# Attention scores computed a second time, with the keys on the partitions

## The chip, the cores and the metric

The kernel runs on the 8 cores of one Trainium2 chip. The work is split by image, four of the 32 images to a core, and every core runs the same program on its own share. The metric is the device time in microseconds of the slowest core. Names used below: PE or TensorE (matmuls, with PEld its weight loads), VectorE (DVE), ScalarE (ACT), GpSimd (POOL), SP (the engine whose queue issues the transfers), SBUF (working memory of 128 partitions), PSUM (the banks that TensorE writes).

## The reference

A fused block: a token stage turns each 64x64 image into 256 tokens of 64 channels, 128 text tokens are appended (384 in all), and then come an attention block, a first expert block, a gated block and a second expert block, each added to the tokens. The change concerns the first attention block, a differential attention: each of 8 heads has two score maps of depth 16, two softmaxes, and a common value of 32 channels.

```
b, n, dim = x.shape                     # 32, 384, 64; x is layer-normed
q, k -> (8 heads, 2 maps, 384, 16); v -> (8 heads, 384, 32)
a = softmax(q k^T / sqrt(16))           # over the keys, both maps
out = (a[map 0] - lambda * a[map 1]) @ v
out = layernorm over the 32 channels of a head, * gamma + beta, * (1 - lambda_init)
out = out * sigmoid(x Wg + bg);  return out @ Wout + bout
```

## The kernel before

The program is three stages with a barrier between them: `tok_stage`, `attention_stage`, `token_stage` (expert and gated blocks), and a store. Every engine has its own instruction list, written out by hand; semaphores order them. No planner is used: the order on each engine is that of the code.

Scores need more precision than bf16, so queries and keys are split into three bf16 parts (high, middle, low) and six pairs of parts are stacked along the contraction: `qe` and `ke` hold 96 rows = 6 pairs x 16, for 16 maps of 384 tokens. To get there, `attention_stage` projects the tokens of the next image (task "qk", 4 matmuls), ScalarE writes the high part, VectorE the rest (L1122), GpSimd splits it in two more parts (`split`, L776 and L778), SP stores the parts to DRAM (L113, four stores of 288 KB) and loads them back, spread over partitions (L120, twelve loads of 192 KB). `qe` and `ke` exist twice and alternate by image: the first pair is `n_qe`, `n_ke`, the second `a_qe`, `a_ke`.

A unit is one tile of 128 queries of one head: 24 units per image, 96 in all. For each unit TensorE multiplies the query tile with all 384 keys for both maps (L840), VectorE takes the negated maximum over the keys (L1053), ScalarE takes the exponential with that as bias and accumulates the row sums (L971), TensorE transposes the 2 x 3 blocks of exponentials (L850), VectorE copies one map's transposes to SBUF (L1081) and ScalarE the other's (L979). For every four units TensorE multiplies values and transposed exponentials, four heads side by side in four strips of 32 output rows (L859), ScalarE copies the result (L984), TensorE turns it back (task "ot", L889), and VectorE scales it by the inverse row sums and subtracts the second map (`mix`, L1104 to L1116).

Small matmuls share one PSUM bank, `misc`, and are handed out by a table from unit number to task: "ht", "qk", "vg" prepare the next image; "ot" is the output of four units; "ft" and "op" finish the image before; "rn", "rl" prepare the routing of the next stage. The head norms (`centre`, `deviations`, `gated`) of the image before run on GpSimd beside the loop, those of the last image partly on VectorE after it.

The loop runs with a small lead:

```
scores(*unit(n, k, u + 2))        # TensorE, step u
transposes(*unit(n, k, u - 1))
outputs(b, kb, v // 4, ...)       # in steps u % 4 in (1, 2)
```

On SP's queue, per image: three stores, three loads, one store, nine loads; they are issued as the parts are ready, about half an image ahead of their use.

## Time and profile before

| | us |
|---|---|
| three runs, median | 571.19 |
| three runs, lowest and highest | 567.08, 571.21 |
| the profiled execution | 567.03 |
| its span on core 1, the slowest | 565.3 |
| cores, shortest to longest span | 558.1 to 565.3 |
| TensorE busy in the span | 447.3 |
| VectorE busy | 334.3 |
| ScalarE busy | 275.6 |
| GpSimd busy | 133.1 |

Times in rows are microseconds from the start of the span unless marked ns. Busy time of TensorE is modelled from pipelined matmuls and includes their ends. A line number names the line of the kernel before that issued an instruction; `out<-in` are tiles, with partitions x elements. In a listing of groups the columns are busy time, mean duration of one in ns, and the idle time of the engine just before them with what ended it.

### The profile page before, as it was taken

What the parts mean: (1) busy time and instruction counts of PE and PEld (TensorE: products, weight loads), DVE (VectorE), ACT (ScalarE), POOL (GpSimd) and SP (SyncE); (2) the same over time, 40 slices, a digit from 0 to 9 for tenths busy, and PEclk for the clock granted to TensorE, in tenths of its full rate; (3) what the DMA queues carried; (4) which work ended last, traced back from release to release, by engine and by line L of the source; (5) the groups of instructions that cost most, each with busy time, mean ns of one, the idle gap of its engine ahead of it and who ended that gap; (6) DMA issues with size and microseconds to landing.
All of it is one profiled execution on the core that took longest, in us unless ns stands there. A gap on an engine that the chain in (4) does not pass through costs nothing. (4 is left out here: it accounts for less than half of the span.)

```text
span 565.3 us, 8466 instructions; the slowest of 8 cores (558.1 to 565.3 us)
## 1 busy us (share of the span) xinstructions
PE 447.3 (79%) x3064; PEld 250.4 (44%) x3064; DVE 334.3 (59%) x670; ACT 275.6 (49%) x708; POOL 133.1 (24%) x103
## 2 busy tenths in 40 slices
PE   1478989761899889989997987378978878689885
PEld 1134434320566556656575765224534433224223
DVE  1434774741787999889888997721545432642341
ACT  1313323320799889968987874044422314342430
POOL 0093070310130137415720282230010010000000
PEclk9978999995699999999999999559667556899997
DMA  8940000196059019602910000000000000000001
GB/s 231 332 141 0 1 2 0 33 151 67 1 120 133 2 44 141 72 1 80 158 17 2 1 3 1 0 2 0 2 0 0 1 0 0 1 1 1 0 0 29
DMA packets 22297, 25.04 MB, mean 44 GB/s; under 512 B 3184, under 2 KB 21616, under 8 KB 21744
## 3 DMA queue, kind: packets, MB, share of 16 engines
q1 hardware_dynamic: 22256, 24.50, 22.3%
q8 instruction: 25, 0.41, 0.3%
q14 instruction: 16, 0.13, 0.1%
HBM read 19.38 MB, written 5.11 MB: 43 GB/s over the span
## 5 line engine op out<-in xcount | busy, mean ns | idle before, releaser
L971 ACT ACTIVATE a_e<-a_s,a_nmx 128x384 f32<-128x384 f32 x192 | 111.5, 595 | 15.3 <-DVE a_nmx L1053 14.9
L1053 DVE TENSOR_REDUCE a_nmx<-a_s 128x2 f32<-128x768 f32 x96 | 91.2, 951 | 10.7 <-PE a_s L840 10.2
L850 PE MATMUL a_t<-w,a_e 128*128 128x128 f32 x576 | 86.5, 282 | 8.5 <-DVE a_dt L1081 7.0
L850 PEld LDWEIGHTS a_t<-w,a_e 128*128 128x128 f32 x576 | 68.1, 144 | 29.4 <-DVE a_dt L1081 11.6
L1719 DVE TENSOR_TENSOR k_gw<-k_gl,k_w 128x768 f32<-128x768 f32 x32 | 30.5, 954 | 48.7 <-PE k_a L1475 38.4
L1664 ACT ACTIVATE k_gl<-k_l 128x768 f32<-128x768 f32 x36 | 29.1, 811 | 50.5 <-PE k_l L1581 50.5
L1081 DVE COPY a_dt<-a_t 128x384 f32<-128x384 f32 x96 | 51.8, 540 | 0.5 <-PE a_t L850 0.3
L979 ACT COPY a_dt<-a_t 128x384 f32<-128x384 f32 x96 | 47.6, 496 | 7.4 <-PE a_t L850 7.3
L840 PE MATMUL a_s<-n_ke,n_qe 96*128 96x384 bf16 x96 | 25.5, 351 | 21.3 <-SPq L764 16.4
L971 ACT ACTIVATION_READ_ACCUMULATOR a_e<-a_s,a_nmx 128x1 f32 x192 | 41.7, 217 | 0.0
L1581 PE MATMUL k_l<-k_hTr,w 64*128 64x384 f32 x144 | 39.6, 610 | 1.6 <-ACT k_r1wTf L1619 1.6
L1475 PE MATMUL k_a<-k_gw,w 128*64 128x384 f32 x128 | 31.3, 575 | 0.0
L840 PE MATMUL a_s<-a_ke,a_qe 96*128 96x384 bf16 x96 | 24.1, 332 | 3.0 <-ACT a_e L971 2.9
L840 PEld LDWEIGHTS a_s<-n_ke,n_qe 96*128 96x128 bf16 x96 | 8.0, 102 | 33.8 <-SPq L764 16.5
L1581 PEld LDWEIGHTS k_l<-k_hTr,w 64*128 64x128 f32 x144 | 13.2, 210 | 20.9 <-ACT k_gl L1664 10.1
L1585 PE MATMUL k_w<-k_r1wTb,k_pick 32*128 32x384 bf16 x32 | 11.9, 371 | 12.5 <-DVE k_gw L1719 11.6
L790 POOL TENSOR_TENSOR a_ro<-a_vo,a_half 128x24 f32<-128x24 f32 (+2 forms) x5 | 17.4, 3487 | 15.7 <-DVE a_vo L1098 15.7
L256 POOL TENSOR_TENSOR t_rr<-t_va,t_half 128x64 f32<-128x64 f32 x2 | 21.1, 10548 | 0.0
L859 PE MATMUL a_av<-a_dt,a_val 128*32 128x128 f32 x576 | 20.9, 281 | 0.0
L859 PE MATMUL a_av<-a_dt,n_val 128*32 128x128 f32 x576 | 20.7, 277 | 0.0
L601 DVE TENSOR_TENSOR t_tb<-t_kv,t_qx 128x512 f32<-128x512 f32 x16 | 11.0, 692 | 16.0 <-PE t_kv L366 16.0
L406 PE MATMUL t_b<-t_p,w 128*128 128x512 f32 x32 | 16.4, 595 | 3.1 <-DVE t_p L629 3.1
(367 smaller groups left out, 784.8 us busy)
## 6 DMA issues: line engine op xcount, KB each, us to landing
n_scratch<-n_parts SPq DMA_DIRECT2D x16, 288.0 KB, 3.5
w<-pack_dram SPq DMA_DIRECT2D x1, 3920.0 KB, 32.2
n_qe<-n_scratch SPq DMA_DIRECT2D x12, 192.0 KB, 7.1
n_ke<-n_scratch SPq DMA_DIRECT2D x12, 192.0 KB, 9.2
a_qe<-n_scratch SPq DMA_DIRECT2D x12, 192.0 KB, 6.0
a_ke<-n_scratch SPq DMA_DIRECT2D x12, 192.0 KB, 7.6
x_r<-x_dram SPq DMA_DIRECT2D x1, 2048.0 KB, 12.3
t_x<-x_dram SPq DMA_DIRECT2D x1, 2048.0 KB, 22.1
```

Of the source, the lines that this page charges most:

```text
L256: pl.tensor_tensor(rr[:, :, :, :].rearrange("p a b c -> p (a b c)"), va[:, :, :, :].rearrange("p a b c -> p (a b c)"), half[:, 0:64], ALU. ...
L840: mm = pe.matmul(s_ps[u % 2][:, m, 0:L], qe[k][:, 2 * hd + m, 128 * ic:128 * ic + 128], ke[k][:, 2 * hd + m, :], start=True, stop=True)
L850: mm = pe.transpose(t_ps[m][:, 128 * j:128 * j + 128], E[u % 3][:, m, 128 * j:128 * j + 128], W("ident"))
L859: mm = pe.matmul(av_ps[32 * q:32 * q + 32, 128 * m:128 * m + 128], val[k][:, j, DV * (4 * (g % 2) + q):DV * (4 * (g % 2) + q + 1)], DT[g % ...
L971: a = act.activation(E[u % 3][:, m, :], s_ps[u % 2][:, m, 0:L], ACT.Exp, bias=nmx[:, u % 4, m:m + 1], accum_out=Z[k][:, u, m:m + 1])
L979: act.copy(DT[(u // 4) % 2][:, 0, u % 4], t_ps[0][:, 0:L].rearrange("p (a b) -> p a b", b=128)).then_inc(s["dt0"], 1)
L1053: v.tensor_reduce(nmx[:, u % 4, :], s_ps[u % 2][:, :, 0:L], AX_X, ALU.max, negate=True).then_inc(s["mx"], 1)
L1081: v.tensor_copy(DT[(u // 4) % 2][:, 1, u % 4], t_ps[1][:, 0:L].rearrange("p (a b) -> p a b", b=128)).then_inc(s["dt1"], 1)
L1475: mm = pe.matmul(a_ps[64 * f:64 * f + 64, 0:L], W("w2", 128 * e + C * f, C), src[:, f, :], start=(e == 0), stop=(e == NE - 1))
L1581: mm = pe.matmul(l_ps[at % 2][:, f, 0:L], Wr("w1", half, F1 * e + 128 * f, 128), hT["r1"][half, n], start=True, stop=True)
L1664: act.activation(gl[tile % 3][:, :, :], l_ps[at % 2][:, :, 0:L], ACT.Gelu).then_inc(s["l_used"], 1)
L1719: v.tensor_tensor(gw[e % 2][:, :, :], gl[(NE * n + e) % 3][:, :, :], w_ps[:, 0:L].unsqueeze(1).broadcast_to([128, 2, L]), ALU.mult).then_i ...
```

## The change

The scores are still computed with the queries on the partitions, but only for the maxima. A second time they are computed transposed, keys on the partitions and 384 queries along the row, from the same `qe` and `ke` with their roles exchanged. The exponentials of those lie as the value matmul needs them, so the transposes and both copies go. The maximum of a query now varies along the row and can't be a bias; it enters the contraction instead: `ke` gets three constant rows of ones and `qe` three rows that hold the negated maximum in three bf16 parts (99 rows). The row sums come from the value matmul: the last of the 32 value channels is replaced by a column of ones, and since the values' weights are centred over each head's 32 channels ahead of time (`centred_values`, in the stage before), the missing channel is the negated sum of the other 31 (`heads_a`), and the head norm needs no mean.

The path of the maxima, per group of six units (two heads, three tiles): VectorE's six maxima; GpSimd's four small operations `split_shift` (128 x 12 elements); TensorE's task "nt", three small matmuls with a bf16 identity; ScalarE's copy to `nT`; SP's copy `shift_rows` of 12 rows to three partitions of `qe`; TensorE's `shifted_scores`. For this the maxima run 14 units ahead (`AHEAD`), so before step 0 there is a lead-in of 14 units, in which the next image's projections are done as well (`PRIMING`). Steps are now in groups of heads, not of query tiles. The value matmul has 384 columns per strip and two heads with two maps in the four strips; "ot" has three transposes per group of six units in place of two per four.

On SP's queue the order is a fixed list: stores, maxima copies and the twelve loads of an image (`loads`) follow one another. The loads of images 2 and 3 wait until the second scores of the image that last used the buffer are done. On GpSimd the splits, the small maxima operations and the head norms are in one fixed list. On VectorE the next image's norm comes before the first maximum.

The diff, cut to its core:

```diff
+KR = 96 + 3
-    front["qe"], front["ke"] = (sb(n, [96, 16, L], BF16) for n in ("qe", "ke"))
+    front["qe"], front["ke"] = (sb(n, [KR, 16, L], BF16) for n in ("qe", "ke"))
...
+                pl.memset(front["ke"][96:KR, :, :], 1.0).then_inc(s["e_ones0"], 1)
...
+                def centred_values():
+                    values = W("avg", 0, INNER, rows=65).rearrange("p (h d) -> p h d", d=DV)
+                    v.wait_ge(s["w_rest"], 16)
+                    v.tensor_reduce(vsum[:, :], values, AX_X, ALU.add).then_inc(s["e_vsum"], 1)
+                    v.wait_ge(s["e_vsum"], 1)
+                    v.tensor_scalar(vneg[:, :], vsum[:, :], -1 / DV, None, ALU.mult).then_inc(s["e_vneg"], 1)
+                    v.wait_ge(s["e_vneg"], 1)
+                    v.tensor_tensor(values, values, vneg[:, :].unsqueeze(2).broadcast_to([65, HEADS, DV]), ALU.add).then_inc(s["e_vcent"], 1)
+                    v.wait_ge(s["e_vcent"], 1)
+                    v.memset(values[0:64, :, DV - 1], 0.0)
+                    v.memset(values[64:65, :, DV - 1], 1.0).then_inc(s["e_vw"], 1)
...
+    AHEAD = 14
+        FRAMES = [
+            {1: ("nt", 1), 4: ("vg", 1, 0), 5: ("vg", 1, 1), 6: ("vg", 1, 2), 7: ("nt", 2), 8: ("ht", 2), 9: ("ot", 0), 10: ("qk", 2, 0),
+             11: ("qk", 2, 1), 13: ("nt", 3), 14: ("qk", 2, 2), 15: ("ot", 1), 16: ("qk", 2, 3), 19: ("nt", 4), 21: ("ot", 2)},
...
+        PRIMING = {2: ("ht", 1), 4: ("qk", 1, 0), 6: ("qk", 1, 1), 8: ("nt", 0), 10: ("qk", 1, 2), 12: ("qk", 1, 3)}
...
+                def shift_rows(g):
+                    sp.wait_ge(s["nT"], g + 1)
+                    sp.dma_start(qe[g // GROUPS % 2][96:KR, Q * (g % GROUPS):Q * (g % GROUPS) + Q, :],
+                                 nT[g % 2][:, :]).then_inc(s["nx"], 16)
...
+                def loads(m):
+                    if m >= 2:
+                        sp.wait_ge(s["st"], 2 * U * (m - 1))
+                    for side in range(2):
+                        load_parts(sp, scratch, qe[m % 2], ke[m % 2], (s["q_dram"], s["k_dram"]), m - 1, s["qe"], side, range(6))
+
+                stores(1, (0,))
+                shift_rows(0)
+                stores(1, (1, 2, 3))
+                shift_rows(1)
+                loads(1)
+                shift_rows(2)
+                sp.wait_ge(s["qe"], 192)
+                stores(2, (0, 1))
+                shift_rows(3)
+                stores(2, (2, 3))
+                shift_rows(4)
+                loads(2)
+                for g in range(5, 9):
+                    shift_rows(g)
+                sp.wait_ge(s["qe"], 384)
+                stores(3, (0, 1, 2, 3))
+                shift_rows(9)
+                loads(3)
+                for g in range(10, ALL_GROUPS):
+                    shift_rows(g)
...
+                def split_shift(g):
...
+                    pl.tensor_tensor(part[:, :, 0, :], shift, nothing, ALU.add).then_inc(s["nhi"], 1)
...
+                    pl.tensor_tensor(nr[:, :, :], shift, part[:, :, 0, :], ALU.subtract).then_inc(s["nrest"], 1)
...
+                    pl.tensor_tensor(part[:, :, 1, :], nr[:, :, :], nothing, ALU.add).then_inc(s["nmid"], 1)
...
+                    pl.tensor_tensor(part[:, :, 2, :], nr[:, :, :], part[:, :, 1, :], ALU.subtract).then_inc(s["nlo"], 1)
...
+                split(2, 3)
+                split_shift(4)
+                split_shift(5)
+                gate_plus_one(0)
+                deviation(3)
+                heads(0, lambda i: split_shift(6 + i))
+                for c in range(4):
+                    split(3, c)
...
+                def shifted_scores(t):
+                    n, g, j, a = unit_of_scores(t)
+                    hd = 2 * (g % GROUPS) + a
+                    if t % ROWS == 0:
+                        pe.wait_ge(s["nx"], 16 * g + 16)
+                    if t == U:
+                        pe.wait_ge(s["ones1"], 1)
                     for m in range(2):
...
+                        if t >= 1:
+                            pe.wait_ge(s["ex"], 2 * t + m - 1)
+                        pe.matmul(st_ps[m][:, 0:L], ke[n % 2][:, 2 * hd + m, 128 * j:128 * j + 128], qe[n % 2][:, 2 * hd + m, :],
+                                  start=True, stop=True).then_inc(s["st"], 1)
+
+                def outputs(g, j):
...
+                    for q in range(Q):
+                        hd = 2 * (g % GROUPS) + q // 2
+                        mm = pe.matmul(av_ps[32 * q:32 * q + 32, 0:L], val[n % 2][:, j, DV * hd:DV * hd + DV], ET[g % 2][:, q, j, :],
+                                       start=(j == 0), stop=(j == NT - 1))
...
+                for t in range(AHEAD):
+                    scores(t)
+                    if t in PRIMING:
+                        run(PRIMING[t])
+                for t in range(LAST + 1):
+                    if t + AHEAD < END:
+                        scores(t + AHEAD)
+                    if t < END:
+                        shifted_scores(t)
+                    if t >= 3 and t % 2 and (t - 3) // ROWS < ALL_GROUPS:
+                        outputs((t - 3) // ROWS, (t - 3) % ROWS // 2)
+                    if t in TASKS:
+                        run(TASKS[t])
...
-                        a = act.activation(E[u % 3][:, m, :], s_ps[u % 2][:, m, 0:L], ACT.Exp, bias=nmx[:, u % 4, m:m + 1],
-                                           accum_out=Z[k][:, u, m:m + 1])
+                        act.wait_ge(s["st"], 2 * t + m + 1)
+                        act.activation(ET[g % 2][:, 2 * a + m, j, :], st_ps[m][:, 0:L], ACT.Exp).then_inc(s["ex"], 1)
...
-                def second_map(n, u):
-                    v.wait_ge(s["t1_ps"], U * n + u + 4)
...
+                for part in range(7):
+                    norm(1, part)
+                maxima(0)
+                maxima(1)
...
+                for t in range(LAST + 2):
+                    n, u = t // U, t % U
+                    old = TASKS.get(t - 1)
+                    if old and (old[0] != "ot" or t <= END):
+                        evac(*old)
+                    if t + AHEAD < END:
+                        maxima(t + AHEAD)
```

## Rows read from the trace of the kernel before

**Rows 1.** The list of cores: span and mean granted TensorE clock.
```profile
core 1: 565.3 us, clock 0.870
```

**Rows 2.** By stretch: length, busy us of PE PEld DVE ACT POOL, clock, DMA share, GB/s.
```profile
200.00:250.00 50.00, 45.81 (x519) 31.81 (x518) 44.25 (x86) 42.93 (x136) 22.80 (x17) 1.00 0.51 73
```

**Rows 3.** Groups by line, 139 to 350 us: busy us, mean ns.
```profile
L971 ACT ACTIVATE a_e<-a_s,a_nmx 128x384 f32<-128x384 f32 x192 | 111.5, 595 | 15.3 <-DVE a_nmx L1053 14.9 <-PE a_t L850 0.2
...
L1053 DVE TENSOR_REDUCE a_nmx<-a_s 128x2 f32<-128x768 f32 x96 | 91.2, 951 | 10.7 <-PE a_s L840 10.2
...
L1081 DVE COPY a_dt<-a_t 128x384 f32<-128x384 f32 x96 | 51.8, 540 | 0.5 <-PE a_t L850 0.3
...
L979 ACT COPY a_dt<-a_t 128x384 f32<-128x384 f32 x96 | 47.6, 496 | 7.4 <-PE a_t L850 7.3
...
L971 ACT ACTIVATION_READ_ACCUMULATOR a_e<-a_s,a_nmx 128x1 f32 x192 | 41.7, 217 | 0.0
...
L1112 DVE TENSOR_TENSOR a_mixed<-a_misc,a_rzl 128x256 f32<-128x256 f32 x23 | 9.8, 425 | 4.6 <-PE a_misc L889 3.9
...
L995 ACT ACTIVATE n_parts<-a_misc 128x384 bf16<-128x384 f32 x12 | 5.9, 492 | 2.8 <-PE a_misc L883 2.4
```

**Rows 4.** Timeline of TensorE: projections, and one unit (start us, us).
```profile
200.21 0.81 PE L883 MATMUL a_misc<-n_hT,w 128*128 128x384 f32 x2
...
318.45 0.49 PE L840 MATMUL a_s<-a_ke,a_qe 96*128 96x384 bf16 x2
...
318.78 0.82 PE L850 MATMUL a_t<-w,a_e 128*128 128x128 f32 x6
...
319.53 0.86 PE L859 MATMUL a_av<-a_dt,a_val 128*32 128x128 f32 x24
```

**Rows 5.** View of the scores' tile: first and last start of their matmuls.
```profile
L840 PE MATMUL a_s<-n_ke,n_qe x96: 323/327/528, 139.0 to 288.8; 96*128 96x384 bf16 x96
...
L840 PE MATMUL a_s<-a_ke,a_qe x96: 323/326/527, 187.7 to 340.8; 96*128 96x384 bf16 x96
```

**Rows 6.** Timeline of TensorE: the last matmuls with the values.
```profile
348.18 1.52 PE L859 MATMUL a_av<-a_dt,a_val 128*32 128x128 f32 x48
```

**Rows 7.** Groups by line, GpSimd, 139 to 350 us.
```profile
L790 POOL TENSOR_TENSOR a_ro<-a_vo,a_half 128x24 f32<-128x24 f32 x3 | 12.5, 4173 | 14.3 <-DVE a_vo L1098 14.3
...
L778 POOL TENSOR_TENSOR n_parts<-n_rest,n_parts 128x384 bf16<-128x384 f32 x12 | 11.0, 916 | 0.9
...
L772 POOL TENSOR_TENSOR n_rs<-n_ve,a_half 128x3 f32<-128x3 f32 x3 | 2.6, 864 | 52.5 <-DVE n_ve L1072 52.5
```

**Rows 8.** SP's issues of loads, and DMA share where transfers fade.
```profile
163.29 2.44 SPq L120 DMA_DIRECT2D a_qe<-n_scratch  x3
...
213.34 2.00 SPq L120 DMA_DIRECT2D n_qe<-n_scratch  x3
...
181.00:182.00 1.00, 1.00 (x17) 0.83 (x18) 1.00 (x2) 0.81 (x3) 0.00 (x0) 1.00 0.26 35
...
234.00:235.00 1.00, 1.00 (x10) 0.87 (x9) 1.00 (x3) 0.79 (x3) 0.00 (x0) 1.00 0.34 36
```

**Rows 9.** Issues in the view of transfers: KB each, median us to landing.
```profile
w<-pack_dram SPq DMA_DIRECT2D x1, 3920.0 KB, 32.2
...
a_ke<-n_scratch SPq DMA_DIRECT2D x12, 192.0 KB, 7.6
...
h<-txt_dram SPq DMA_DIRECT2D x1, 128.0 KB, 31.9
```

**Rows 10.** Busy time by stretch around a pause of TensorE.
```profile
306.00:308.00 2.00, 0.52 (x7) 0.36 (x10) 2.00 (x4) 1.01 (x3) 1.33 (x1) 1.00 0.00 0
...
310.00:312.00 2.00, 2.00 (x23) 1.61 (x25) 1.78 (x4) 1.05 (x3) 0.00 (x0) 0.50 0.03 8
```

**Rows 11.** Timeline: VectorE beside GpSimd.
```profile
333.67 1.81 POOL L745 TENSOR_TENSOR a_o<-a_oc,a_bet 128x768 f32<-128x768 f32 x1
...
333.72 1.79 DVE L1108 TENSOR_TENSOR a_rzl<-a_rz,a_lamv 128x8 f32<-128x8 f32 x1
```

679 lines of the change are left out of this document (301 added, 378 removed), and 8 rows, old and new, of the table FRAMES.

## The prediction

> **What bounds the kernel now.** I read the list of cores first: core 1 is the slowest, with a granted clock of 0.870, and its trace is used throughout [rows 1]. The profiled execution took 567.03 us around a span of 565.3 us. The table by stretches comes next. Between 200 and 250 us TensorE is busy 45.8 us of 50, VectorE 44.3, ScalarE 42.9, at a granted clock of 1.00, which is 2.4 GHz [rows 2]: no single engine bounds the attention stage, three take turns. The listing by line says with what: per unit (one image, one head, one tile of 128 queries; 96 units) VectorE spends 0.95 us on the maxima and 0.54 on a copy of the transposed exponentials, ScalarE two exponentials of 0.60, two accumulator reads of 0.22 and a copy of 0.50 [rows 3]. The timeline shows how TensorE takes one unit: scores start at 318.45, transposes at 318.78, values at 319.53, so scores hold it for 0.33 us, six transposes for 0.75, and 12 value matmuls (24 records) for about 0.70 every second unit [rows 4]. The view by tile gives the pitch: image 2's last scores start at 288.8 and image 3's last at 340.8, 24 units in 52.0 us or 2.17 each; the first scores start at 139.0 [rows 5]. The last value matmul ends at 349.7 [rows 6]. The stretch to change is therefore 139.0 to 349.7, 210.7 us.
>
> **The change, part by part.**
>
> *Engine work per unit.* TensorE loses the transposes (0.75) and gains a second pair of score matmuls (0.33, the same 384 columns; 99 rows in place of 96 change no column count). The values keep their column count: four strips times 384 columns replace three times four times 128, so 0.70 per two units stays. Per image there are also the small matmuls that share one PSUM bank (called tasks): outputs 4 x 0.42 (three transposes of 0.14, from 0.82 for six [rows 4]), maxima 4 x 0.3, four projections of 0.65 (0.81 for the pair of pieces less its 0.16 tail [rows 4]), three of 512 columns of 0.85 (that times 512/384), and four smaller ones worth 2.7: together 10.7 us. TensorE's own sum is 12 x (4 x 0.33 + 0.70) + 10.7 = 35 us per image, 1.46 us a unit, against about 1.83 before. VectorE loses the copy and keeps 0.95 plus mixing, some 1.4. ScalarE loses copy and accumulator reads, and its exponential loses the bias operand: an activation of 384 columns without one took 0.49 [rows 3], so two cost about 1.0, and 1.35 with tasks.
>
> *Pitch of the new loop.* There are two PSUM banks for the second scores, and TensorE works in order. In an even step it has only 0.66 us of score work, then waits for the exponentials of that step before it can refill the banks in the odd step: 0.36 from first matmul to ScalarE (a pair takes 0.49 to its end, the second half 0.16 later [rows 4]), 2 x 0.49 for the exponentials, and 0.1 to restart, together 1.45. The odd step then adds 0.16 for its second bank, 0.70 of values and the next first scores of 0.33. Two steps take 2.65 us without tasks. Some 3.4 us of an image's tasks fall in the even steps' waits. An image takes 12 x 2.65 + 10.7 - 3.4 = 39.1 us, 1.63 a step. Bounds: 1.46 if TensorE never waits; 1.93 if it loses as before between its own sum and the pitch (1.63 x 2.17/1.83). I take 1.63, because the waits are already in it.
>
> *Lead-in (new).* VectorE must take 13 maxima before the first second score: 12.4 us at 0.95. Ahead of them it now runs the next image's norm: six steps of at most 0.4, as the mixing of 256 columns takes 0.43 [rows 3], and GpSimd's power of 0.86 [rows 7], with hand-overs 3.4 us. Three evacuations of the projections, 0.54 by the row of the copy plus about 0.5 of waiting for TensorE and ScalarE each, add 3.2, small operations 1.0. Sum 20.0, from 139.0 to 159.0, in which ScalarE has almost nothing to do. Should TensorE run at half clock there, a pair of scores takes 0.65 and still hides behind a maximum; a projection of 1.3 doesn't quite, which the 0.5 of waiting is for.
>
> *Transfers on SP's queue.* This is where I expect most of the gain to go. An image's twelve loads of 192 KB are one train. Before, the first was issued at 163.3 and the transfers faded at 181.6; the other buffer's train ran from 213.3 to 234.4 [rows 8]. That is 18.3 and 21.1 us, each with a store of 288 KB and gaps inside; without those I take 17 us for the one buffer pair and 20.4 for the other. Before, nothing waited for them. Now the small copies that carry the maxima sit on the same queue. The view of transfers shows what a small transfer behind a large one pays: the 128 KB of text, issued last, took 31.9 us, as the 3920 KB ahead of it took [rows 9].
> Image 1: the last projection is split on GpSimd (two operations of up to 0.92 [rows 7]) until 161.6, the second maxima copy and the train go out at about 164.5, the train lands at 181.5. Step 10 needs it and would come at 177 (ten steps of 1.63 from 159.0, the first few at half clock). TensorE waits about 5 us.
> Image 2: its train may start only when step 23's second scores are done (buffer reuse), so 13.4 steps after 182, at 203.5. The maxima copy of step 30 is issued behind it and lands at 224.5. Without that, step 30 would come 6.7 steps after the train's start, at 214.4: a wait of 10 us.
> Image 3: its train is queued behind the copy that belongs to step 54, which waits for GpSimd's splits, until about step 51: 224.5 + 21 x 1.63 + 2.5 = 261.2. It lands at 278.7; step 58 would come at 272.6: 6 us.
> After such a stop the clock falls. At 306 to 308 us TensorE was busy 0.52 us of 2; the granted clock was 0.50, 1.2 GHz, at 310 to 312 [rows 10] and back a little later. I charge 2.5 us for each of the two longer stops, the ends being 0 and 5.
>
> *The rest of the loop.* From step 58 at 278.7: 24 steps of 1.58 (no projections) and 2.5 for the clock, to 319.1; the last 15.5 steps have no first scores and take 1.25: 338.5. Against 349.7 that is 11.2 us. The tail after the last values has the same chain with one group's mixing fewer: -1. Centring the value weights adds five short VectorE operations to the stage before, of at most 0.43 each by the row of the mixing, beside its waits for TensorE: 0 to 2, I take 0.5. Memsets of the constant rows: GpSimd idles at the start, so nothing; the second one lies ahead of step 24, also covered.
>
> *Sum.* Lead-in 20.0, to step 10 22.5, to step 23 22.0, to step 30 21.0, to step 51 36.7, to step 58 17.5, to step 82 40.4, to the end 19.4: 199.5 against 210.7, and with the small terms 11.7 us less, so 555.3 against the profiled execution's 567.0. The median of the three runs shown is 571.2 and the lowest 567.1, so the same step from the median gives 559.5. I say 559.
>
> **A rule weighed.** VectorE's product of 8 columns took 1.79 us at 333.72, ending within 0.03 us of a GpSimd addition that had begun at 333.67 and took 1.81 [rows 11]. The Trainium skill, page "SBUF — State Buffer", section "SBUF: two separate sides", says that the two engines share a port pair as an exclusive lock, held for the whole instruction; the trace agrees. By that rule GpSimd's 64 new small operations cut both ways, and its long ones meet fewer VectorE operations than before (16 mixings in place of 24), so it moves my sum by under 2 us and is inside the pitch's bounds.
>
> **The rivals.**
> 1. *No stops: the train is not in the way*, because the small copies overtake it or the pitch is so long that they have landed. All waits and clock losses go: 5 + 10 + 6 + 5, 26 us, 533. For it: a load of the train lands 7.6 us after its own issue in the median [rows 9], less than the ten steps it has. Against it: the 31.9 us of the small transfer [rows 9], and image 2's start at step 23.
> 2. *The loop doesn't get shorter enough.* TensorE's transposes were cover for the other engines' work, and the pitch is near 1.83: 58 free steps x 0.2 = 11.6 us, all of the gain, 571. For it: before, VectorE and ScalarE were nearly as busy as TensorE [rows 2].
> 3. *GpSimd is late, slower than before.* Each of 16 groups of six steps needs GpSimd to split its maxima in four dependent operations, in order behind powers of 4.17 us and splits of 0.92 [rows 7]; TensorE waits for them inside a task with everything queued behind it. Nearest rows give 0 to 0.92 for each small operation, so 0 to 3.7 us a group; I took 1.2, hidden. About 13 groups lie in the loop: 2 us late each is 26 us, 585. It turns the sign from 0.9 us a group on, and is slower by over 1% from 1.3.
>
> **How the numbers follow.** Forecast 0.46 (551 to 566), rival 1 0.17, rival 2 0.20, rival 3 0.14, the rest (a clock that stays at 1.2 GHz in the loop) 0.03. The bounds of the pitch, 58 x (-0.17 to +0.30), give 549 to 577 around the forecast. Taking in most of rival 1 and of rival 3's near side: 537 to 580. A measurement here can tell about 1%. Faster by over 1% is most of the forecast and rival 1: 0.61; within 1%: 0.21; slower: 0.18.
>
> **What would show it.** In the new profile: a lead-in near 20 us with ScalarE idle; a pitch near 1.6 between trains; three idle stretches of TensorE put down to transfers, the longest ahead of the 31st second score, each followed by a half clock; transposes of exponentials gone. I am wrong if TensorE's idle time is put down to GpSimd's splits (rival 3), if nothing waits on SP's copies (rival 1), or if the lead-in is much longer than 20 us.

## The result and the profile after

The changed kernel takes 585.07 us (median of 4 runs, 581.15 to 586.78), the kernel before beside it 570.42 (4 runs): 1.0259 times as long, 95% interval 1.0191 to 1.0326. Forecast were 559 us and faster; the time lies above the range of 537 to 580. The profiled execution took 584.57 us; its slowest core is again core 1, now at a lower granted clock than in [rows 1].

```profile
core 1: 582.8 us, clock 0.824
```

The table by stretches (columns as in [rows 2]) shows what was forecast and what was not. Three stretches are nearly empty: TensorE is busy 1.3 of 10 us, 3.7 of 13 and 3.3 of 12. Outside them it is busy 29.8 of 35 and 37.9 of 43, while VectorE and ScalarE, 44 and 43 of 50 in [rows 2], have come down to 31 and 25 of 43: TensorE is now by far the busiest of the three.

```profile
180.00:190.00 10.00, 1.33 (x5) 0.83 (x6) 1.07 (x3) 0.15 (x1) 0.00 (x0) 0.65 0.80 78
190.00:225.00 35.00, 29.84 (x175) 11.32 (x174) 25.23 (x41) 20.58 (x49) 10.81 (x21) 0.95 0.41 68
225.00:238.00 13.00, 3.67 (x19) 1.54 (x17) 3.18 (x6) 2.37 (x7) 3.29 (x6) 0.72 0.95 95
...
290.00:302.00 12.00, 3.25 (x19) 1.25 (x11) 3.36 (x7) 1.05 (x3) 11.42 (x9) 0.59 0.76 73
302.00:345.00 43.00, 37.94 (x244) 16.15 (x243) 31.08 (x50) 24.85 (x59) 8.90 (x17) 0.90 0.01 2
```

The groups of instructions show that the prices were right: the exponential without bias and accumulator takes 493 ns (forecast 490, 595 in [rows 3]), the maxima 952 as before, a second score of 99 rows the same as a first one of 96 (364 against 361 and 377).

```profile
L1086 DVE TENSOR_REDUCE a_nmx<-a_s 128x2 f32<-128x768 f32 x96 | 89.8, 952 | 55.1 <-PE a_s L916 54.9
L1024 ACT ACTIVATE a_et<-a_st 128x384 f32<-128x384 f32 x192 | 84.3, 493 | 69.7 <-PE a_st L930 67.0
...
L916 PE MATMUL a_s<-a_ke,a_qe 96*128 96x384 bf16 x96 | 26.5, 361 | 21.1 <-DMA a_ke<-n_scratch 17.9
...
L930 PE MATMUL a_st<-n_qe,n_ke 99*128 99x384 bf16 x96 | 28.7, 364 | 1.5 <-ACT a_et L1024 0.3
```

The list of TensorE's waits (total, times, longest) names the stops. Loads (`a_ke`) hold the first scores twice, steps 10 and 58, and the 9 KB copy of the maxima (`a_qe<-a_nT`) holds the second scores once, step 30: 27.2 us. Then come waits that the forecast had at nothing: 8.0 us for VectorE's maxima, and 6.3 for GpSimd's splits of them (`a_np`), these at steps 1, 13, 49 and 79.

```profile
PE a_s L916 <- DMA a_ke<-n_scratch: 17.9, 2, 9.1
...
PE a_st L930 <- DMA a_qe<-a_nT: 9.3, 1, 9.3
PE a_s L916 <- DVE a_nmx L1086: 8.0, 9, 2.8
PE a_misc L963 <- POOL a_np L836: 6.3, 4, 2.3
```

SP's timeline has the second train, against [rows 8]: twelve loads issued from 215.14 on, the small copy behind them from 222.44, and TensorE's second scores of step 30 start when that copy has landed, at 237.04.

```profile
215.14 2.77 SPq L122 DMA_DIRECT2D n_qe<-n_scratch  x6
217.96 4.44 SPq L122 DMA_DIRECT2D n_ke<-n_scratch  x6
222.44 1.43 SPq L777 DMA_DIRECT2D a_qe<-a_nT  x1
...
237.04 0.82 PE L930 MATMUL a_st<-a_qe,a_ke 99*128 99x384 bf16 x2 [9.33 <-DMA a_qe<-a_nT]
```

An odd step and the even step behind it, on TensorE at full clock (compare [rows 4]): second scores 217.84, values 218.34, the task (the split maxima's transposes) 219.00; then the even step's first scores 219.27 and second scores 219.60; then the next odd step's first scores 219.93, behind them the wait for exponentials up to 220.51 that the forecast described.

```profile
217.84 0.56 PE L930 MATMUL a_st<-a_qe,a_ke 99*128 99x384 bf16 x2
218.34 0.85 PE L942 MATMUL a_av<-a_et,n_val 128*32 128x384 f32 x8
219.00 0.33 PE L963 MATMUL a_misc<-a_identb,a_np 128*12 128x128 bf16 x3
219.27 0.50 PE L916 MATMUL a_s<-a_ke,a_qe 96*128 96x384 bf16 x2
219.60 0.49 PE L930 MATMUL a_st<-a_qe,a_ke 99*128 99x384 bf16 x2
219.93 0.49 PE L916 MATMUL a_s<-a_ke,a_qe 96*128 96x384 bf16 x2
220.51 0.72 PE L930 MATMUL a_st<-a_qe,a_ke 99*128 99x384 bf16 x2
```

For all that follows the stage is cut at the start of a step's first exponential, and each length is the median of the eight cores' traces, so that neither the slowest core nor the stage ahead plays in. "Lead" is the lead-in up to step 0. "Loop" runs from the first scores to the end of the last values, and so has the 2 to 6 us behind step 95 as well; it was 210.5 us in the kernel before and is 226.4 now. In the traced execution of memset_ft cores 4 to 7 were 1.4% longer than cores 0 to 3 at a lower clock; cores 0 to 3 alone give its loop 182.5 us.

```
us from step to step    lead  0-10 10-24 24-30 30-49 49-58 58-72 72-82 82-95   loop   whole kernel
changed kernel          18.6  28.0  27.3  20.9  33.7  29.0  22.8  22.2  21.9  226.4   585.07
no_trains               18.6  18.8  26.3  10.8  32.3  20.1  21.8  21.8  23.7  196.7   557.83
shift_on_act            18.6  26.5  28.1  17.7  34.3  26.5  23.5  22.4  25.5  225.6   586.32
halves                  18.6  21.3  27.1  11.6  32.7  21.6  22.1  22.4  25.5  205.8   561.80
vector_splits           22.5  26.8  27.7  21.2  35.9  26.1  22.8  20.4  22.9  227.6   587.66
halves_sp               18.6  18.7  26.3  10.8  32.3  20.1  21.8  21.8  22.0  195.0   555.75
pool_order              18.6  21.0  24.6  10.8  32.3  16.7  21.8  20.2  22.5  190.6   552.56
warm                    19.3  21.0  24.6  10.8  32.3  16.7  23.5  19.4  22.1  191.8   548.63
spread                  18.6  21.0  24.6  10.8  32.3  16.7  21.8  22.1  25.5  196.6   554.22
memset_ft               18.7  15.9  24.6  10.8  32.3  16.7  21.8  21.3  17.7  183.3   541.36
tasks_early             18.7  19.6  26.5  13.2  35.8  18.3  23.6  23.3  22.0  207.7   566.62
order_alone             18.7  27.0  25.6  20.8  34.4  26.1  22.8  21.0  17.7  217.1   575.62
short_projections       18.7  15.9  23.1   9.4  31.9  15.4  21.8  22.3  17.7  179.2   535.05
```

### The profile page after: what moved, and what is told of

Same layout as the page of the kernel before. It is cut to its first block and busy times, and to the rows that moved or that the text cites. A ratio compares the mean times of both kernels' runs of the same rounds, so it can differ in the third digit from the quotient of the medians.

```text
span 582.8 us, 5672 instructions; the slowest of 8 cores (577.0 to 582.8 us)
## 1 busy us (share of the span) xinstructions
PE 435.5 (75%) x1960; PEld 190.6 (33%) x1960; DVE 292.7 (50%) x541; ACT 214.0 (37%) x428; POOL 150.7 (26%) x166
## 5 line engine op out<-in xcount | busy, mean ns | idle before, releaser
L1024 ACT ACTIVATE a_et<-a_st 128x384 f32<-128x384 f32 x192 | 84.3, 493 | 69.7 <-PE a_st L930 67.0
L916 PE MATMUL a_s<-n_ke,n_qe 96*128 96x384 bf16 x96 | 27.2, 377 | 21.4 <-PEq L74 16.4
L916 PE MATMUL a_s<-a_ke,a_qe 96*128 96x384 bf16 x96 | 26.5, 361 | 21.1 <-DMA a_ke<-n_scratch 17.9
L930 PE MATMUL a_st<-a_qe,a_ke 99*128 99x384 bf16 x96 | 28.6, 365 | 11.8 <-DMA a_qe<-a_nT 9.3
L1489 PE MATMUL k_a<-k_gw,w 128*64 128x384 f32 x128 | 31.4, 575 | 0.0
L930 PE MATMUL a_st<-n_qe,n_ke 99*128 99x384 bf16 x96 | 28.7, 364 | 1.5 <-ACT a_et L1024 0.3
L942 PE MATMUL a_av<-a_et,n_val 128*32 128x384 f32 x192 | 23.2, 558 | 0.5
L942 PE MATMUL a_av<-a_et,a_val 128*32 128x384 f32 x192 | 23.0, 557 | 0.3
L848 POOL TENSOR_TENSOR a_ro<-a_vo,a_half 128x24 f32<-128x24 f32 (+2 forms) x5 | 17.0, 3413 | 22.5 <-DVE a_vo L1121 22.5
L819 POOL TENSOR_TENSOR n_parts<-n_rest,n_zero 128x384 bf16<-128x384 f32 x12 | 9.9, 825 | 44.5 <-DVE n_rest L1151 44.5
L410 PE MATMUL t_b<-t_p,w 128*128 128x512 f32 x32 | 18.3, 657 | 3.1 <-DVE t_p L648 3.1
L1595 PEld LDWEIGHTS k_l<-k_hTr,w 64*128 64x128 f32 x144 | 13.2, 210 | 20.9 <-ACT k_gl L1678 10.1
L916 PEld LDWEIGHTS a_s<-a_ke,a_qe 96*128 96x128 bf16 x96 | 8.4, 103 | 33.1 <-DMA a_ke<-n_scratch 18.3
L930 PEld LDWEIGHTS a_st<-a_qe,a_ke 99*128 99x128 bf16 x96 | 9.6, 104 | 26.9 <-ACT a_et L1024 11.4
```

Of the source, the lines that this page charges most:

```text
L410: pe.matmul(bps[c % 2][:, :], W("selT", 128 * c, 128), p2[:, :], start=True, stop=True).then_inc(s["b_ps"], 1)
L916: mm = pe.matmul(s_ps[t % 2][:, m, 0:L], qe[n % 2][0:96, 2 * hd + m, 128 * ic:128 * ic + 128], ke[n % 2][0:96, 2 * hd + m, :], start=True, ...
L930: pe.matmul(st_ps[m][:, 0:L], ke[n % 2][:, 2 * hd + m, 128 * j:128 * j + 128], qe[n % 2][:, 2 * hd + m, :], start=True, stop=True).then_in ...
L942: mm = pe.matmul(av_ps[32 * q:32 * q + 32, 0:L], val[n % 2][:, j, DV * hd:DV * hd + DV], ET[g % 2][:, q, j, :], start=(j == 0), stop=(j == ...
L1024: act.activation(ET[g % 2][:, 2 * a + m, j, :], st_ps[m][:, 0:L], ACT.Exp).then_inc(s["ex"], 1)
L1489: mm = pe.matmul(a_ps[64 * f:64 * f + 64, 0:L], W("w2", 128 * e + C * f, C), src[:, f, :], start=(e == 0), stop=(e == NE - 1))
```

## The experiments

**Theory A:** the three stops and the half clock behind them are the whole loss. **Theory B:** the new loop is slow by itself. The first four kernels set them against each other, together with rival 3.

**No trains** (no_trains). Both buffer pairs become one, and the loads go.

```
-        qe, ke = ([front[n], sb(n, [KR, 16, L], BF16)] for n in ("qe", "ke"))
+        qe, ke = ([front[n], front[n]] for n in ("qe", "ke"))
...
-                loads(1)
```

> Left out: the 36 loads that bring the queries and keys of images 1 to 3 into SBUF; all four images are computed with those of image 0, in one buffer pair, with the same instructions otherwise, the stores and the copies of the maxima included. Theory A (the loss is the three stops behind the trains of loads, and the half clock after them): the 27.2 us of idle TensorE go, and some 7 us of half clock with them, so about 550 (545 to 556). Theory B (the new loop is slow by itself, and under the stops lie other waits that take their place): the stops go, but what VectorE and GpSimd gained in them is lost again, so 565 or more. The pitch outside the old stops stays near 1.85 by B and falls below 1.65 by A.

Measured: 557.83 us, 0.9778 of before (0.9744 to 0.9812). The time lies between the two theories, and each holds in part. The loop falls by 29.7 us, nearly all at the places of the stops: 9.2, 10.1 and 8.9 us. But with no stop at all steps 0 to 82 still take 151.9 us, 1.85 each, where the forecast had 1.63 and 1.58.

**The small copies on a queue of their own** (shift_on_act).

```
                         act.copy(nT[m % 2][:, :], misc[0:12, 0:L]).then_inc(s["nT"], 1)
+                        act.wait_ge(s["nT"], m + 1)
+                        act.dma_start(qe[m // GROUPS % 2][96:KR, Q * (m % GROUPS):Q * (m % GROUPS) + Q, :], nT[m % 2][:, :]).then_inc(s["nx"], 16)
```

> The 16 small copies of the maxima are issued by ScalarE on a queue of its own, right behind its copy that makes them; SP's queue keeps stores and trains. Theory A (step 30 waits because its 9 KB copy stands behind 2.3 MB in one queue): the stop at step 30 goes; image 2's own first scores meet the train at step 34 instead and wait about 4 us; train 3 starts some 5 us earlier, as nothing of GpSimd stands ahead of it, so the stop at step 58 falls from 8.8 to about 4. The stop at step 10 stays at 9. Together 574 (570 to 579). Rival (a small copy is slow beside a train whatever its queue, because the 16 engines are full): step 30 still waits 8 us or more, and the time stays within 583 to 590.

Measured: 586.32 us, 1.0227 (1.0143 to 1.0312): the rival. In this kernel's timelines (core 1) the copy is issued at 213.94 on ScalarE's queue, the last loads are issued until 217.39, and step 30's second scores start at 228.52: 14.6 us after the issue. In the changed kernel, behind the train on SP's queue, it was 14.6 as well (222.44 to 237.04); over all eight cores it was 13.7 to 14.7 here and 14.0 to 15.4 there. Counted from its issue, a queue of its own brings the small copy nothing.

```profile
213.94 0.73 ACTq L1037 DMA_DIRECT2D a_qe<-a_nT  x1
...
209.77 2.77 SPq L122 DMA_DIRECT2D n_qe<-n_scratch  x6
212.58 4.81 SPq L122 DMA_DIRECT2D n_ke<-n_scratch  x6
...
228.52 0.82 PE L912 MATMUL a_st<-a_qe,a_ke 99*128 99x384 bf16 x2 [6.06 <-DMA a_qe<-a_nT]
```

This is what the Trainium skill, page "DMA: Bandwidth & Descriptors", section "Issuing engines are not separate DMA queues", says: whatever engine starts them, transfers run on the same 16 engines and mix there. The trace agrees. The stops did shrink, to 4.5, 6.0 and 3.8 us on the slowest core, core 2: SP waits for no copy ahead of trains 1 and 3, and the copy of step 30 goes out 4.2 us behind its train's first load and not 7.3. What that gave was lost again, in part on ScalarE and in part in the last 13 steps (25.5 us for 21.9), as the next two runs show.

**Trains cut by heads** (halves). Copies still on ScalarE's queue; heads 0 to 3 are loaded first, into a buffer that is free 12 steps earlier.

```
+                    for half in range(2):
+                        if m >= 2:
+                            sp.wait_ge(s["st"], 2 * U * (m - 1) - (U if half == 0 else 0))
+                        at = slice(8 * half, 8 * half + 8)
...
+                                sp.dma_start((qe, ke)[side][m % 2][16 * g:16 * g + 16, at, :], scratch[part, side, at].rearrange("m d n -> d m n"))\
+                                    .then_inc(s[("qe", "qe_late")[half]], 16)
```

> As the kernel with the copies on ScalarE's queue, and each train is cut in two by heads: first the six pieces of Q and six of K for heads 0 to 3, then those of heads 4 to 7, each half with its own semaphore; the first half of images 2 and 3 may start 12 steps earlier. All bytes are still moved. Theory A: a half lands in about 10.5 us, before it is needed at steps 10, 34 and 58, and no stop is left: as without trains, 550 to 557. Theory B (the loop is slow by itself): 565 or more. Third possibility (24 smaller loads of 96 KB take longer than 12 of 192 KB, so each train takes 30 us or more): part of the stops stays, 560 to 575.

Measured: 561.80 us, 0.9854 (0.9818 to 0.9891). No stop is left, and the sign has turned. But it is slower than without trains, and up to step 82 steps with a copy are the ones that are longer: ScalarE's timeline has 0.73 us of issuing (`ACTq`) behind the cast that makes the copy's data, and the next exponentials stand behind it.

```profile
178.31 0.47 ACT L1045 CAST a_nT<-a_misc 12x384 bf16<-12x384 f32 x1 [0.16 <-PE a_misc L955]
178.81 0.73 ACTq L1047 DMA_DIRECT2D n_qe<-a_nT  x1
```

**Halves, with the copies back on SP's queue between them** (halves_sp).

```
+                loads(1, 0)
+                shift_rows(2)
+                loads(1, 1)
...
+                shift_rows(4)
+                loads(2, 0)
+                shift_rows(5)
+                loads(2, 1)
```

> The trains in halves by heads, as before, but the small copies go back to SP's queue, set between the halves. In the run with ScalarE's queue each step in which ScalarE issued a copy was 0.6 to 0.7 us longer than the same step with SP issuing it (2.31 against 1.64 at step 7, 4.33 against 3.64 at step 13), 15 times in the loop. Theory A (that was the cost of issuing on the engine that the loop waits for): 10 us less, 552 (548 to 556), no stop. Rival (a small copy behind a half train, about 10 us, stops the loop again, or the late half comes late): stops of some us at steps 12, 24, 30 or 60, and 558 to 568.

Measured: 555.75 us, 0.9764 (0.9721 to 0.9807). Its stages are those of the kernel without trains to within 0.1 us up to step 82: with all bytes moved, the trains cost nothing. The loop is 10.8 us shorter than with ScalarE issuing, as expected, but not for that reason alone: 7.0 lie in steps 0 to 82, the rest behind them, in the clock. On most cores TensorE waits 3.6 us at step 89 in this kernel (2.6 with ScalarE issuing), and the granted clock falls to 0.50 (1.2 GHz). On some cores it stays there to the end, and steps 82 to 95 take 25.5 us: seven of eight with ScalarE issuing, three of eight here. The kernel `spread` below has five such cores with no copy on ScalarE, so this share is not shown to be the issuing.

The stops, with the whole trains against these halves, were worth 226.4 - 195.0 = 31.4 us: 28.3 in the three stages that hold them, and 3.8 behind them (10 to 24, 30 to 49, 58 to 82: 1.0, 1.4 and 1.4), where the clock recovers (medians don't add up exactly).

**The splits of the maxima on VectorE** (vector_splits; rival 3, tried with the trains still whole).

```
                     v.tensor_reduce(nmx[g % 4][:, ic, a, :], s_ps[t % 2][:, :, 0:L], AX_X, ALU.max, negate=True).then_inc(s["mx"], 1)
+                    if t % ROWS == ROWS - 1:
+                        split_shift(g)
```

> The four small operations that split the maxima into three bf16 parts run on VectorE, right behind the sixth maximum of a group, and no longer on GpSimd; nothing else. Theory of the late GpSimd (rival 3): the 6.3 us that TensorE waits for GpSimd at steps 1, 13, 49 and 79 go, and train 3 is no longer held back by it: 577 (574 to 580). Rival (VectorE has no room either: four dependent operations of some 0.25 us, 1 us per group, push the next maxima back, and TensorE waits for these): no change, 583 to 592.

Measured: 587.66 us, 1.0288 (1.0243 to 1.0333): the rival. TensorE waits for GpSimd no more (49 to 58: 29.0 to 26.1), but the lead-in, bound by VectorE, is 3.9 us longer, and 30 to 49 2.2. The edit also changed what GpSimd's memset of the second buffer's ones waits for, and the memset met VectorE: on core 1 an operation on 3 columns took 4.49 us just behind the start of step 0 (see pool_order). On whole trains, then, giving VectorE all the splits wins nothing; moving only the late ones was not tried.

**GpSimd's list in another order** (pool_order), on the halves: a split of maxima goes ahead of the work that TensorE wants later (one of four such moves is shown).

```
-                split(2, 0)
-                split(2, 1)
                 split_shift(3)
+                split(2, 0)
+                split(2, 1)
```

> As the halves on SP's queue, and in GpSimd's list the splits of the maxima of groups 1, 3, 9 and 14 stand ahead of the splits of projections, the memsets and the products that they stood behind. Theory A (rival 3 in its place: TensorE waits 1.3, 1.6, 2.3 and 1.2 us for these four splits at steps 1, 13, 49 and 79, and runs at half clock after the longest): 6 to 9 us less than the halves on SP's queue, 545. Rival (GpSimd's time is what counts, and what is moved back is waited for in turn): the same within 2 us.

Measured: 552.56 us, 0.9711 (0.9678 to 0.9745); the loop 4.4 us shorter. At steps 13 and 49 all was won that was expected: 26.3 to 24.6, 20.1 to 16.7. But 0 to 10 became 2.3 longer. With the list shorter ahead of it, GpSimd's memset of the second buffer's ones came 0.2 us earlier (2.47 us behind step 0's first exponential and not 2.70), and met VectorE. The timelines of core 3, first of this kernel, then of the halves:

```profile
156.41 5.23 DVE L1112 TENSOR_SCALAR n_nm<-n_sm 128x3 f32<-128x3 f32 x1
156.48 5.17 DVE L1105 TENSOR_REDUCE a_nmx<-a_s 128x2 f32<-128x768 f32 x1
...
156.40 5.21 POOL L884 MEMSET a_ke<- 3x6144 bf16 x1 [0.45 <-issue]
```

```profile
162.44 0.18 DVE L1107 TENSOR_SCALAR n_nm<-n_sm 128x3 f32<-128x3 f32 x1
163.54 0.96 DVE L1100 TENSOR_REDUCE a_nmx<-a_s 128x2 f32<-128x768 f32 x1 [0.92 <-PE a_s L930]
164.41 0.35 DVE L1110 TENSOR_TENSOR n_hc<-h,n_nm 128x192 f32<-128x192 f32 x1
...
162.66 5.21 POOL L882 MEMSET a_ke<- 3x6144 bf16 x1
```

In the one, an operation on 3 columns takes 5.23 us and ends with the memset; the maxima behind it are held too. In the other the same operation was done 0.04 us before the memset began, and a reduction and an addition of two operands beside the memset took their usual 0.96 and 0.35. It is not one case: in the four kernels in which this operation met the memset (vector_splits, pool_order, warm, spread), it ended 0.03 us behind the memset on all eight cores. So the lock of [rows 11] depends on the form of the operation. The Trainium skill, page "SBUF — State Buffer", section "SBUF: two separate sides", makes that distinction: a VectorE operation in a two-port mode takes the lock, one with two SBUF inputs contends only with a GpSimd operation that reads SBUF, which a memset doesn't. The trace agrees; that the operation on 3 columns runs in such a mode is not shown by any run.

**Small matmuls to hold the clock** (warm).

```
+                def spin(bank, count):
+                    for i in range(count):
+                        pe.matmul(bank[:, 0:128], identb[:, :], identb[:, :], start=True, stop=True)
```

> As the kernel with GpSimd's new order, and TensorE gets small matmuls of 128 columns into banks that are free, whose results nothing reads: 8 in each gap of the lead-in without a task and ahead of steps 2 and 3, 32 ahead of steps 72 and 89, 6 in each step from 84 on. Theory A (the half clock after idle TensorE is worth 15 slow steps out of 95, each about 1 us longer than at full clock; the last steps take 1.6 to 2.0 us and not the predicted 1.25 because of it): 6 to 12 us less than the kernel without them, the last 13 steps in 17 to 18 us. Rival (these steps wait for other engines anyway, or the small matmuls come in the way): the same or up to 4 us more.

Measured: 548.63 us, 0.9642 (0.9584 to 0.9699). The interval overlaps that of the kernel without them, but each of its runs is shorter than each run without, at the medians by 3.9 us. The median loop is no shorter, 191.8 against 190.6; the longest of the eight cores is, 194.0 against 198.1. From 300 to 320 us core 3 had a granted clock of 1.00 against 0.85 (first with the small matmuls, then without):

```profile
300.00:320.00 20.00, 17.45 (x175) 9.75 (x175) 15.18 (x34) 11.54 (x29) 13.46 (x10) 1.00 0.01 2
...
300.00:320.00 20.00, 14.34 (x88) 4.88 (x86) 14.21 (x31) 11.11 (x28) 13.42 (x10) 0.85 0.01 2
```

The last 13 steps took 22.1 against 22.5: on the median core the small matmuls cost about what the clock gave. What they take away is the worst case: without them one core of eight keeps the half clock behind step 89 to the end and takes 25.5 us, with them none does. That this is the whole of the 3.9 us was not shown.

**VectorE's variance block spread over three steps** (spread).

```
-                    if t == 2 * U + 22:
-                        variance(v, s, "r0", 0, first_pair, r0["norm"])
+                    if 2 * U + 22 <= t < 2 * U + 25:
+                        variance(v, s, "r0", 0, first_pair, r0["norm"], t - 2 * U - 22)
```

> As the kernel with GpSimd's new order, and VectorE's six operations of the first routing's variance, which stand in one block of 2.6 us behind step 70, are set in three steps of two. Theory A (TensorE's wait of 2.4 us for maxima at step 72, and the half clock in steps 73 to 75, come from that block): 3 to 5 us less than the kernel without it. Rival (VectorE has no slack around these steps, so the wait only divides): the same within 1.5 us.

Measured: 554.22 us, 0.9728 (0.9689 to 0.9766): nothing won. The wait of 2.4 us at step 72 fell to 0.4, and one of 3.5 us came at step 73: GpSimd's list has the power that waits for this variance ahead of the next split of maxima, and TensorE waited for that. The loop is even 6.0 us longer than without the spreading, but only 1.9 of it is in steps 72 to 82; the rest lies behind them, where the half clock stays to the end on five cores of eight and on one without.

```profile
290.53 0.48 PE L982 MATMUL a_misc<-a_identb,a_np 128*12 128x128 bf16 x3 [3.53 <-POOL a_np L848]
```

**The memset early, image 2's outputs late** (memset_ft).

```
                 deviation(1)
+                pl.memset(ke[1][96:KR, :, :], 1.0).then_inc(s["ones1"], 1)
...
-17: ("ft", 2, 0), 18: ("ft", 2, 1), 20: ("op", 2), 21: ("ot", 14)}
+20: ("ft", 2, 0), 21: ("ot", 14), 22: ("ft", 2, 1), 23: ("op", 2)}
```

> As the kernel with GpSimd's new order, with two moves: the memset of the second buffer's rows of ones goes to the head of GpSimd's list, behind the first power, and the transposes and the projection of image 2's outputs (steps 89, 90 and 92) go to steps 92, 94 and 95, as GpSimd has their input only then. Theory A (in the kernel with the new order VectorE's 18-element scalar operation and the maxima behind it took 5.2 us each beside GpSimd's 5.2 us memset, and TensorE waited 3.3 us for them at step 3; and it waited 3.6 us for GpSimd at step 89): both waits go with the half clock behind them, 7 to 9 us less, the loop near 183 us and the whole 545. Rival (what is moved meets another engine there: the memset a VectorE operation in the lead-in, the late outputs the tail): 0 to 3 us less.

Measured: 541.36 us, 0.9475 (0.9450 to 0.9499), the shortest of the kernels that leave nothing out: 5% faster than before. The loop fell by 7.3 us, 5.1 at the start and 4.8 in the last 13 steps, with 1.1 lost at 72 to 82, where the cores lie further apart than that, and 1.2 behind step 95. My reason for the wait at step 89 was not the one the trace gives. It is put down to VectorE's mixing, which stands behind the block of routing operations, and these take turns with GpSimd's products by the same lock: 24 columns in 1.50 and 1.79 us, each ending with the GpSimd operation that began with it (core 3 of the halves). That this block is the whole wait was not tried; the late outputs only step around it. On all eight cores the last 13 steps now run at full clock.

```profile
315.25 1.50 DVE L1365 TENSOR_SCALAR x_r<-x_r 128x24 f32<-128x24 f32 x1
316.86 1.79 DVE L1370 TENSOR_TENSOR x_r<-x_r 128x24 f32<-128x24 f32 x1
318.69 0.18 DVE L1372 TENSOR_REDUCE x_r<-x_r 128x6 f32<-128x24 f32 x1
...
315.24 1.48 POOL L762 TENSOR_TENSOR a_o<-a_o,a_ro 128x768 f32<-128x768 f32 x1
316.80 1.81 POOL L764 TENSOR_TENSOR a_oc<-a_o,a_gam 128x768 f32<-128x768 f32 x1
```

**The tasks ahead of the second scores in even steps** (tasks_early).

```
                         scores(t + AHEAD)
+                    if t in TASKS and t % 2 == 0 and t < END:
+                        run(TASKS[t])
                     if t < END:
                         shifted_scores(t)
```

> As the run before, and in even steps TensorE issues the step's extra task (a projection or a transposition) ahead of the second scores and no longer behind them. Theory A (the prediction hid 3.4 us of tasks per image in TensorE's wait for the exponentials in even steps; the runs show these steps longer by the whole task, as the task stands behind the wait and not ahead of it): the wait of 0.15 to 0.5 us per even step covers part of the task, 4 to 8 us less in the loop. Rival (ScalarE then gets its scores later by what TensorE spends on the task, and nothing is won): the same within 2 us.

Measured: 566.62 us, 0.9922 (0.9895 to 0.9949), 24.4 us of loop lost: worse than the rival. A task needs the shared bank, which the task before leaves only when VectorE or ScalarE has emptied it; that wait now stands ahead of ScalarE's next input. Step 28 in the timelines of core 3, first as it was, then with the task ahead: second scores at 201.86 with the task's wait of 0.47 behind them, against a wait of 0.79 and the task first, and second scores at 215.92.

```profile
201.53 0.49 PE L936 MATMUL a_s<-a_ke,a_qe 96*128 96x384 bf16 x2
201.86 0.49 PE L950 MATMUL a_st<-a_qe,a_ke 99*128 99x384 bf16 x2
202.82 1.12 PE L977 MATMUL a_misc<-w,n_hT 128*128 128x512 f32 x2 [0.47 <-DVE a_mixed L1153]
```

```profile
213.67 0.49 PE L936 MATMUL a_s<-a_ke,a_qe 96*128 96x384 bf16 x2
214.95 1.13 PE L977 MATMUL a_misc<-w,n_hT 128*128 128x512 f32 x2 [0.79 <-DVE a_mixed L1155]
215.92 0.49 PE L950 MATMUL a_st<-a_qe,a_ke 99*128 99x384 bf16 x2
```

**The moves without the halves** (order_alone: GpSimd's order, memset, late outputs, on whole trains).

> The changed kernel with its whole trains on SP's queue, and only the moves on the other engines: GpSimd's new order, the memset at its head, the late transposes of image 2's outputs. Beside halves these moves were worth 11.7 us of the loop (195.0 to 183.3). Theory A (a step won ahead of a stop is lost again in it, as the train that ends the stop is started by stores or by a step that is not moved as far): 4 to 7 us less than the changed kernel, 580. Rival (the stops only add to the rest): 11 us less or more, 574 or below.

Measured: 575.62 us, 1.0106 (1.0067 to 1.0145): the loop 9.3 us shorter than the changed kernel's, against 11.7 beside the halves. Neither expectation: of the 2.8 us won in steps 0 to 10 only 1.0 is left ahead of the first stop, most of the rest adds up. Without its stops removed the change stays slower than the kernel before.

**Projections of images 2 and 3 cut to 16 columns** (short_projections).

```
+                N = lambda m, full: full if m == 1 else 16
...
+                        pe.matmul(misc[:, 0:N(m, L)], W("aqk", 128 * c, 128), hT[:, 0:N(m, L)], start=True, stop=True).then_inc(s["qk_ps"], 1)
```

> As the kernel with the early memset and the late transposes, but left out is most of the projections of images 2 and 3: TensorE's 8 matmuls of 384 columns and 6 of 512 are cut to 16 columns each (their results, and all that follows from them, are then not the reference's); the work of the other engines on them is unchanged. They take 8 x 0.65 + 6 x 0.85 = 10.3 us, 7.3 of it in even steps. Theory A (nothing of the tasks in even steps hides behind the exponentials, against the 3.4 us per image that the prediction hid): 8 to 10 us less in the loop, 183.3 to 174. Rival (they were hidden as predicted, and the loop is longer for another reason): 3 to 5 us less, 179.

Measured: 535.05 us, 0.9393 (0.9330 to 0.9455); the loop 4.1 us shorter. That is the rival's figure, but the steps show theory A's mechanism. On core 3 a pair of pieces of 384 columns holds TensorE 0.50 us less when cut, one of 512 columns 0.72, about 8.3 us for all 14. In 11 of the 14 steps nearly all of it comes back (0.5 to 0.7 us each in steps 10, 11, 16, 28 to 30, 46, 47 and 52 to 54); with 0.1 in step 36 that is 6.7 us, 4.3 of it in even steps. Hidden were little more than the tasks of steps 14, 36 and 38. The loop gains less because steps 31 and 55 are 1.2 and 0.8 us longer: coming there earlier, TensorE waits for GpSimd's splits, where it did not wait before (step 31 on core 3, first of this kernel, then of the kernel with the early memset).

```profile
208.44 0.33 PE L985 MATMUL a_misc<-a_identb,a_np 128*12 128x128 bf16 x3 [1.14 <-POOL a_np L848]
```

```profile
209.56 0.33 PE L983 MATMUL a_misc<-a_identb,a_np 128*12 128x128 bf16 x3
```

Steps 14 and 38 take 1.50 us on core 3 with 384 columns and with 16, where an even step without a task takes 0.92 to 1.12. What is left there would be the evacuation, on ScalarE and VectorE, which the forecast charged to nobody; that was not tried by itself.

## Why the prediction was wrong

By its own steps, the loop against the changed kernel's medians: lead-in 20.0 forecast and 18.6 measured; to step 10, 22.5 and 28.0; to 23, 22.0 and 25.0; to 30, 21.0 and 23.3; to 51, 36.7 and 39.7; to 58, 17.5 and 23.1; to 82, 40.4 and 44.9; to the end, 19.4 and 23.7. Together 199.5 and 226.3. Right were the lead-in (to 1.4 us), all durations, the three stops with their places and causes (a train at 10 and 58, the small copy at 30), and the queueing of the small copy. The miss of 26.9 us has three parts, which the runs separate.

- **The stops, 5.4 us.** Forecast 5 + 10 + 6 of waiting and 2 x 2.5 of clock, 26; the halves show 31.4. The step "I take 17 us for the one buffer pair and 20.4 for the other" failed for the 17, which trains 1 and 3 were given: all three took about 21 us from the first issue until the transfers faded (165.8 to 187, 215.1 to 235.8, 276.4 to 297.9), and TensorE went on 1.2 to 1.7 us later. So the waits were 9.1, 9.3 and 8.8 us on core 1 and not 5, 10 and 6; the second, with its 20.4, came out near. The clock's term was too large: 1.0 to 1.4 us behind each stop.
- **What other engines do in their lists, 11.7 us** (halves to the early memset, 195.0 to 183.3). The failed step is "I took 1.2, hidden" for GpSimd's split of a group. Each of the four operations takes 0.21 us, so the price was right; but four of the splits stand in GpSimd's list behind splits of projections, memsets and products, and TensorE waits 6.3 us for them, with everything behind it. With it failed "it moves my sum by under 2 us" for the lock: 2.3 us in one order of the list, and in the changed kernel itself a wait of 3.6 at step 89 on five of the eight cores, behind operations that the lock stretches. Rival 3 was this mechanism, priced as if each group were late by the same amount.
- **The pitch, about 9.8 us**: 183.3 in the best kernel against 199.5 less the 26 of the stops, 173.5. Two steps without a task were right: forecast 2.65, and steps 17 and 18 take 1.60 + 0.92 = 2.52 us, steps 59 and 60 1.82 + 0.92 = 2.74. The tasks were not: from step 24 to 48, with 12 x 2.65 = 31.8, the loop takes 42.2 (10.8 + 32.3 - 0.9 for step 48), so 10.4 us of tasks and not 10.7 - 3.4 = 7.3. The step that failed is "Some 3.4 us of an image's tasks fall in the even steps' waits": the short projections gave 6.7 of about 8.3 us back in their own steps, 4.3 of 5.9 in the even ones. Moving the tasks ahead made it worse. That steps 14 and 38 are bound by evacuation is read and was not tried. The last 13 steps needed 17.7 us where nothing disturbs them, 1.36 each against 1.25. VectorE's block at step 72, 2.4 us and the steps behind it, is in this part too; spreading it only moved it. One bound was worked out wrongly: "1.93 if it loses as before between its own sum and the pitch" takes the factor 2.17/1.83 of 1.63, which has the waits in it already. Of TensorE's own sum, 1.46, it gives 1.73, and steps 0 to 82 of the best kernel take 1.75 each, the wait at step 72 included.

The attention stage's tail was to lose 1 us; from the last values to the last write of `h` it was 16.3 and is 16.2.

The rivals were treated as alternatives, and that was the larger error. "The pitch is near 1.83" was rival 2, for 571, and the loop without stops has 1.85. That the two meet is partly luck: rival 3's waits are within the 1.85, and 1.75 is left when they and the lock are out of the way. The stops of the forecast came on top of them. Had the sum carried both, it would have said 571, no gain; with the 5 us of longer trains and the 4 of the end, known only from the runs, it is 580, and slower.

## What to carry to other kernels

Here small copies that the loop waits for must not share their time with a train of loads, on either queue tried: cut the train so that its first part holds what is needed first, put the copies between the parts, and issue from an engine that the loop doesn't wait for. An engine with slack on average (GpSimd here) is late wherever its list has a small urgent operation behind a long one; go through its list entry by entry, not by its sum. Rivals that can hold at the same time belong in one sum. And a total that meets an expectation is not yet its mechanism: twice here (the copies moved back to SP's queue, the short projections) the steps tell more than the sum.

## What the runs showed of the hardware

- A 9 KB copy issued behind or beside a 2.3 MB train took 14.6 us on core 1 to be usable in both cases, on SP's queue and on ScalarE's (13.7 to 15.4 over all cores).
- Issuing that copy cost ScalarE 0.73 us each time, and moving the copies off it shortened steps 0 to 82 of the loop by 7.0 us.
- The lock between VectorE and GpSimd held an operation of 3 columns for 5.23 us beside a memset (and the reduction behind it, 5.17), but in another kernel neither a reduction from PSUM (0.96) nor an addition of two operands (0.35) beside the same memset; operations of 24 columns took 1.50 and 1.79 us beside GpSimd's products.
- The granted clock went from 0.85 to 1.00 over 20 us with small matmuls; the median loop did not get shorter (191.8 us against 190.6), the longest core's did (194.0 against 198.1).
- After TensorE's wait at step 89 the granted clock fell to 0.50 and on some cores stayed there for the rest of the loop: steps 82 to 95 took 25.5 us on them against 20.8 to 23.0 on the others, on seven, three, five and one of the eight cores in four kernels (halves, halves_sp, spread, pool_order).
